# Transposing the attention matrix of a graph layer by DMA instead of by TensorE

## The diff under test

P of layer 0 is no longer transposed by TensorE. ScalarE takes the exponential twice for each half of a row tile, once with a float16 output (the high part, `p_hi`) and once with a float32 output in place; VectorE subtracts to make the float16 low part `p_lo`. Four transposing DMAs for each row tile, SBUF to SBUF, 128 x 1024 float16 each, put both parts into `pT_hi` and `pT_lo` (two slots), issued by SyncE between the loads of the adjacency matrix. The leaky ReLU goes from VectorE to ScalarE (Prelu). The two PSUM banks of the transposes go, and the ring of scores has five banks. The product of a tile is made in two halves of eight blocks, and the order of the small steps changes with it.

```diff
-E_RING = 3
-PT_RING = 3
+E_RING = 5
...
+        p_hi = sb("p_hi", [P, N], F16)
+        p_lo = sb("p_lo", [P, N], F16)
+        pT_hi = sb("pT_hi", [P, 2, NT, P], F16)
+        pT_lo = sb("pT_lo", [P, 2, NT, P], F16)
...
+            def turn_high(t, half):
+                if t >= 2:
+                    sp.wait_ge(pv_made, 2 * (t - 2) + half + 1)
+                sp.wait_ge(p_hi_full, 2 * t + half + 1)
+                sp.dma_start_transpose(pT_hi[:, t % 2, half * NT // 2:(half + 1) * NT // 2, :],
+                                       p_hi[:, half * EDGE_HALF:(half + 1) * EDGE_HALF]).then_inc(pT_full[t % 2][half], 16)
+
+            def turn_low(t, half):
+                sp.wait_ge(p_lo_full, 2 * t + half + 1)
+                sp.dma_start_transpose(pT_lo[:, t % 2, half * NT // 2:(half + 1) * NT // 2, :],
+                                       p_lo[:, half * EDGE_HALF:(half + 1) * EDGE_HALF]).then_inc(pT_full[t % 2][half], 16)
...
+            for t in range(NT):
+                if t > 0:
+                    load_turned_edges(t, 0)
+                turn_high(t, 0)
...
+                if t + 2 < NT:
+                    load_edges(t + 2, 0)
+                turn_low(t, 0)
+                turn_high(t, 1)
+                if t + 2 < NT:
+                    load_edges(t + 2, 1)
+                turn_low(t, 1)
+                if t > 0:
+                    load_turned_edges(t, 1)
...
-            def turn_p(t, c):
...
-                for m in range(TB):
-                    j = TB * c + m
-                    ins = nc.tensor.transpose(pT_ps[:, c % 2, m * P:(m + 1) * P], probs[:, t % 2, j * P:(j + 1) * P], ident[:])
-                ins.then_inc(pT_turned, 1)
...
+            def make_pv(t, half):
+                pe.wait_ge(pT_full[t % 2][half], 32 * (t // 2 + 1))
...
                     make_e(t + 1, 1)
-                turn_p(t, 0)
-                if more:
                     make_e(t + 1, 2)
-                turn_p(t, 1)
-                if more:
+                    if t > 0:
+                        turn_x1(t - 1)
                     make_e(t + 1, 3)
                 if t == NT - 2:
                     turn_first_s()
                 make_pv(t, 0)
...
+                make_pv(t, 1)
...
+            def leaky(t, half):
+                cols = slice(half * EDGE_HALF, (half + 1) * EDGE_HALF)
+                act.wait_ge(masked_full, NB * t + (half + 1) * NB // 2)
+                nc.scalar.activation(probs[:, t % 2, cols], probs[:, t % 2, cols], ACT.Prelu, alpha=ALPHA
+                                     ).then_inc(leaky_full, 1)
+
+            def exponentials(t, half):
+                cols = slice(half * EDGE_HALF, (half + 1) * EDGE_HALF)
+                if half == 0:
+                    act.wait_ge(shift_full, t + 1)
+                act.wait_ge(leaky_full, 2 * t + half + 1)
+                if t > 0:
+                    act.wait_ge(pT_full[(t - 1) % 2][half], 32 * ((t - 1) // 2 + 1))
+                nc.scalar.activation(p_hi[:, cols], probs[:, t % 2, cols], ACT.Exp,
+                                     bias=shift[:, t % 2:t % 2 + 1]).then_inc(p_hi_full, 1)
+                nc.scalar.activation(probs[:, t % 2, cols], probs[:, t % 2, cols], ACT.Exp,
                                      bias=shift[:, t % 2:t % 2 + 1]).then_inc(probs_full, 1)
-
-            def high_pT(t, c):
...
-            def leaky(t, half):
...
-            def low_pT(t, c):
...
+            def low_p(t, half):
+                cols = slice(half * EDGE_HALF, (half + 1) * EDGE_HALF)
+                dve.wait_ge(probs_full, 2 * t + half + 1)
+                if t > 0:
+                    dve.wait_ge(pT_full[(t - 1) % 2][half], 32 * ((t - 1) // 2 + 1))
+                nc.vector.tensor_tensor(p_lo[:, cols], probs[:, t % 2, cols], p_hi[:, cols], ALU.subtract
+                                        ).then_inc(p_lo_full, 1)
```

More of the change, by code:

```diff
@@ L93, in build_dense @@
         first_s = st.first_s
-        pT_hi = sb("pT_hi", [P, PT_RING, BANK], F16)
-        pT_lo = sb("pT_lo", [P, PT_RING, BANK], F16)
+        p_hi = sb("p_hi", [P, N], F16)
+        p_lo = sb("p_lo", [P, N], F16)
+        pT_hi = sb("pT_hi", [P, 2, NT, P], F16)
+        pT_lo = sb("pT_lo", [P, 2, NT, P], F16)
         adj_in = sb("adj_in", [P, 2, EDGE_HALF], I32)
@@ L125, in build_dense @@
         e_ps = ps("e_ps", [P, E_RING, BANK])
-        pT_ps = ps("pT_ps", [P, 2, BANK])
         out_ps = ps("out_ps", [P, BANK])
@@ L163, in build_dense @@
         leaky_full = sem("leaky_full")
+        p_hi_full = sem("p_hi_full")
         probs_full = sem("probs_full")
-        pT_turned = sem("pT_turned")
-        pT_hi_full = sem("pT_hi_full")
-        pT_lo_full = sem("pT_lo_full")
+        p_lo_full = sem("p_lo_full")
+        pT_full = [[sem(f"pT_full{slot}{half}") for half in range(2)] for slot in range(2)]
         pv_made = sem("pv_made")
@@ L232, in load_turned_edges @@
                              ).then_inc(adjT_loaded[half], 16)
[L234 to L243, removed]
@@ L244, in sync_program @@
-            load_turned_edges(NT - 1, 0)
+            def turn_high(t, half):
[8 more added lines that the diff above has]
+                                       p_lo[:, half * EDGE_HALF:(half + 1) * EDGE_HALF]).then_inc(pT_full[t % 2][half], 16)
@@ new lines, in sync_program @@
+            for half in range(2):
+                load_edges(1, half)
+            sp.dma_start(x_all[:], x.rearrange("(t p) c -> p t c", p=P)).then_inc(x_loaded, 16)
+            for half in range(2):
+                load_turned_edges(0, half)
+            for t in range(NT):
+                if t > 0:
+                    load_turned_edges(t, 0)
+                turn_high(t, 0)
+                if t == NT - 1:
+                    sp.wait_ge(first_s_full, 1)
+                    sp.dma_start(s_first, first_s[:]).then_inc(first_s_stored, 16)
+                if t + 2 < NT:
[7 more added lines that the diff above has]
+                    load_turned_edges(t, 1)
@@ L245, in sync_program @@
             sp.wait_ge(first_s_stored, 16)
-            sp.wait_ge(pT_turned, NB * (NT - 1))
             sp.dma_start(probs[:, (NT - 2) % 2, 0:EARLY * P], s_first.rearrange("r n -> (r n)").partition_broadcast(P)
                          ).then_inc(first_s_loaded, 16)
-            load_turned_edges(NT - 1, 1)
             sp.wait_ge(edge_turned_full, 1)
@@ L301, in keep_warm @@
                 for _ in range(n):
-                    nc.tensor.matmul(pT_ps[:, 1, 0:P], ident16[:], ident16[:], start=True, stop=True)
+                    nc.tensor.matmul(e_ps[:, 4, 0:P], ident16[:], ident16[:], start=True, stop=True)
             def make_a():
@@ L365, in make_h3 @@
                 ins.then_inc(h3_made, 1)
-            def turn_p(t, c):
[L368 to L374, removed]
-                for m in range(TB):
-                    j = TB * c + m
-                    ins = nc.tensor.transpose(pT_ps[:, c % 2, m * P:(m + 1) * P], probs[:, t % 2, j * P:(j + 1) * P], ident[:])
-                ins.then_inc(pT_turned, 1)
[L380 to L383, removed]
+            def make_pv(t, half):
+                pe.wait_ge(pT_full[t % 2][half], 32 * (t // 2 + 1))
+                if t == half == 0:
                     pe.wait_ge(h3_lo_full, H3_UNITS)
                     pe.wait_ge(ones_ready, 1)
-                if c == 0 and t > 0:
+                if half == 0 and t > 0:
                     pe.wait_ge(gat_full, t)
[L388 to L391, removed]
+                for j in range(half * NT // 2, (half + 1) * NT // 2):
+                    w_hi, w_lo = pT_hi[:, t % 2, j, :], pT_lo[:, t % 2, j, :]
                     nc.tensor.matmul(out_ps[:, 0:C + 1], w_hi, h3_hi[:, j, :], start=(j == 0), stop=False)
@@ L451, in tensor_program @@
                         make_h3(7)
+                    if makes_y(t) is not None:
+                        make_y(makes_y(t))
                     make_e(t + 1, 1)
-                turn_p(t, 0)
-                if more:
                     make_e(t + 1, 2)
-                turn_p(t, 1)
-                if more:
+                    if t > 0:
+                        turn_x1(t - 1)
                     make_e(t + 1, 3)
@@ L461, in tensor_program @@
                 make_pv(t, 0)
[L462 to L465, removed]
                 if not more:
@@ L468, in tensor_program @@
                     turn_edgeless()
[L469 to L473, removed]
+                if t > 0 and more:
                     make_q(t - 1)
-                make_pv(t, 3)
+                make_pv(t, 1)
+                if not more:
+                    make_q(t - 1)
             keep_warm(58)
@@ L504, in high_h3 @@
                                      ACT.Copy).then_inc(h3_hi_full, 1)
[L506 to L509, removed]
-                                     bias=shift[:, t % 2:t % 2 + 1]).then_inc(probs_full, 1)
-            def high_pT(t, c):
[L513 to L517, removed]
+            def leaky(t, half):
```

(73 more changed lines are left out.)

## The computation

```python
# layer 0
h1, h2, h3 = inp @ W1, inp @ W2, inp @ W3            # (8, 2048, 256) each
e = einsum('bnd,bmd->bnm', h1, h2)                   # (8, 2048, 2048)
e = leaky_relu(e, 0.2)
e = where(adj > 0, e, -1e12)
attention = softmax(e, axis=-1)
x = layernorm(x + relu(einsum('bnm,bmd->bnd', attention, h3)))
# layer 1
q = (x @ W).reshape(B, N, 4, 64)
e = leaky(q . a_src [i] + q . a_dst [j]), masked by adj, softmax over j
x = layernorm(x + elu(einsum('bijh,bjhd->bihd', attn, q)))
```

## Baseline

| | before |
|---|---|
| time, median of 3 | 466.96 us |
| the profiled execution's own time | 466.67 us |
| its span in the profile, slowest core | 464.8 us |
| spans of the 8 cores | 461.4 to 464.8 us |
| TensorE busy | 397.4 us (86%) |
| VectorE busy | 352.9 us (76%) |
| ScalarE busy | 285.3 us (61%) |
| bytes moved by DMA | 45.90 MB |

### Its profile

One profiled execution on the slowest core, in us unless ns is written; L12 is line 12 of the kernel. 1 busy time (PEld: TensorE's weight loads), 2 busy tenths in 40 slices (PEclk: granted clock), 3 DMA queues, 4 the chain that ended last, 5 costly groups with the idle time before them and its releaser, 6 DMA issues.

```text
span 464.8 us, 9685 instructions; the slowest of 8 cores (461.4 to 464.8 us)
## 1 busy us (share of the span) xinstructions
PE 397.4 (86%) x4024; PEld 356.4 (77%) x4024; DVE 352.9 (76%) x801; ACT 285.3 (61%) x326; POOL 33.1 (7%) x49
## 2 busy tenths in 40 slices
PE   5898999999999999999998858678939885988930
PEld 5887888888888888888886758568939874987930
DVE  1696987797877887778874587779867977796764
ACT  2433555544564545545456678989697967996162
POOL 2400000101110011100111100000000000000111
PEclk9999999999999999999998988799968995999985
DMA  7697654576455675456725020020020000000031
GB/s 185 184 258 240 129 142 127 150 180 181 78 147 148 173 178 139 95 151 167 180 59 155 23 94 1 1 92 2 3 90 1 3 1 0 3 1 4 2 120 62
DMA packets 16807, 45.90 MB, mean 99 GB/s; under 512 B 1581, under 2 KB 6906, under 8 KB 16378
## 3 DMA queue, kind: packets, MB, share of 16 engines
q1 hardware_dynamic: 16762, 45.27, 36.3%
HBM read 43.12 MB, written 2.14 MB: 97 GB/s over the span
## 4 chain that ended last, share of the span: by engine, by line
PE 47%; ACT 22%; DVE 20%; DMA 6%; issue 3%; POOL 1%; SPq 1%; POOLq 0%; ACTq 0%; DVEq 0%
PE e_ps L340 17%; ACT masks L1086 16%; PE out_ps L392 6%; PE out_ps L394 6%; PE out_ps L393 6%; PE pT_ps L377 6%; DVE masks L1209 4%; DVE masks L1211 4%; DMA adjT_in<-adj_turned 4%; DMA probs<-xT 3%; PE x_ps L414 2%; PE y_ps L323 2%; DVE v L1241 2%; PE acc L1006 2%; DVE values L1235 1%
## 5 line engine op out<-in xcount | busy, mean ns | idle before, releaser
L1006 PE MATMUL acc<-v,masks 128*128 128x130 f16 x2048 | 136.0, 227 | 35.7 <-DVE masks L1211 27.4
L1006 PEld LDWEIGHTS acc<-v,masks 128*128 128x128 fp8e4 x2048 | 128.7, 101 | 41.2 <-DVE masks L1211 25.8
L1086 ACT ACTIVATE masks<-probs,d_huge 128x2048 fp8e4<-128x2048 f32 (+2 forms) x71 | 124.5, 1821 | 5.2 <-PE acc L1006 5.2
L517 ACT ACTIVATE pT_hi<-pT_ps 128x512 f16<-128x512 f32 x64 | 38.1, 597 | 87.3 <-PE pT_ps L377 87.3
L392 PE MATMUL out_ps<-h_hi,pT_hi 128*128 128x257 f16 x256 | 71.4, 279 | 3.9 <-DVE pT_lo L677 3.9
L394 PE MATMUL out_ps<-h_hi,pT_lo 128*128 128x257 f16 x256 | 70.5, 275 | 0.0
L393 PE MATMUL out_ps<-h_lo,pT_hi 128*128 128x256 f16 x256 | 70.1, 274 | 0.0
L1209 DVE SCALAR_TENSOR_TENSOR masks<-masks,adjT 128x512 int32<-128x512 int32 (+2 forms) x71 | 44.9, 633 | 27.3 <-ACT masks L1086 27.3
L644 DVE CUSTOM_DVE_ANT_0 probs<-e_ps,edge_bias 128x512 f32<-128x512 f32 x64 | 43.7, 686 | 17.1 <-PE e_ps L340 16.0
L340 PE MATMUL e_ps<-xT_hi,y_hi 128*128 128x512 f32 x128 | 54.3, 424 | 0.0
L677 DVE TENSOR_TENSOR pT_lo<-pT_ps,pT_hi 128x512 f16<-128x512 f32 x64 | 44.0, 687 | 11.8 <-ACT pT_hi L517 11.3
(11 more groups left out here) (147 smaller groups left out, 548.6 us busy)
## 6 DMA issues: line engine op xcount, KB each, us to landing
adj_in<-adj SPq DMA_DIRECT2D x32, 512.0 KB, 9.1
adjT_in<-adj_turned SPq DMA_DIRECT2D x32, 512.0 KB, 6.8
probs<-s_rows SPq DMA_DIRECT2D x3, 1024.0 KB, 4.7
probs<-xT SPq DMA_DIRECT2D x4, 512.0 KB, 10.4
x_all<-x SPq DMA_DIRECT2D x1, 2048.0 KB, 14.2
out<-x_all SPq DMA_DIRECT2D x16, 128.0 KB, 1.7
probs<-s_first SPq DMA_DIRECT2D x1, 832.0 KB, 7.1
q<-w SPq DMA_DIRECT2D x2, 256.0 KB, 8.5
```

What stands on the lines that cost most here:

```text
L1006: ins = nc.tensor.matmul(acc[:, i, 2 * m * E:2 * (m + 1) * E], masks[:, n % RING, m, t * P:(t + 1) * P], v[:, h % 2, j, m].rearrange("p l ...
L1086: nc.scalar.activation(masks[:, n % RING, 0, cols], s_all[:, h % 2, cols], ACT.Relu, bias=d_huge[:, h, j:j + 1], scale=HUGE, saturate=Fals ...
```

## Measured

Change in run time: +1.6%.

The changed kernel takes 475.08 us (median of 4 runs, 472.17 to 477.03) against 466.74 us for the kernel before in the same comparison. The ratio is 1.0165, with a 95% interval from 1.0096 to 1.0234: it is slower by 8 us. I had forecast 447 us.

What follows compares the result with a forecast made beforehand. The prediction took TensorE to bound the kernel where the change acts. From 467 us it took 28 us for the transposes of P and added 8 us for queue waits and the start: 447 us, range 436 to 505 us.

Steps and rivals of the forecast that it cites:

- these go away whole: TensorE's transposes of P in layer 0, on the chain of waits: all 28 us of them come off the time.
- TensorE bounds the middle, and the transposes cost 1.7 us a tile: Layer 0, 50 to 230 us: TensorE is always busy; transposes of P take 1.7 us for each of 16 row tiles.
- The engines' new work: Per tile, ScalarE goes from about 7 to 9 us, VectorE loses 2.8 us; both stay below TensorE's 12 us.
- The DMA queue as the doubt and the rival: Layer 0: transposing DMAs of 2.5 us or more add 3 us in each of 16 tiles, 515 us; slower had 0.42.
- 8 us given back for the queue and the start: Waits on the DMA queue and TensorE's starved start were to add 8 us to the time.

## Looking back

### Why the prediction was wrong

**The main cause.** The changed kernel is slower because the new order of TensorE's work puts the transposition of x1 (the normalised rows of the tile before) right behind the third bank of scores and ahead of the fourth. VectorE makes these rows behind the mask of that same third bank, 0.69 us for the mask and 0.41 us for the rows, so TensorE stands still for 1.1 to 1.2 us in each tile: 13 waits and 15.9 us between 60 and 240 us on the slowest core, and 15.1 us on six of the others. With the transposing DMAs left out from the third tile on, moving the transposition of x1 behind the fourth bank took the kernel from 473.3 to 453.9 us, 19.4 us. With all transposing DMAs in, the same move took the 14 middle tiles from 191.2 to 172.3 us on four cores that kept their clock. The waits make up 16 of these 19 us, by 1.1 to 1.2 us in each of 14 tiles; the other 3 us aren't traced to a row. The whole kernel then took 464.4 us at best, against 466.7 us for the kernel before, and 472.7 us in the median of six, with some cores at a lower clock in four of them. The early x1 eats most of the saving of the transposes, and the two ends of layer 0, 12 us longer, then tip the sum.

**The step that failed** was the one that took 28 us off in full, because "these go away whole", and put nothing for a new wait of TensorE. By stages, the middle saved 24 us but for x1, x1 took 19 us back, and the ends cost 12 us where I gave back 8: 7 us longer in the medians of the cores, 8 us in the kernel's time, against 20 us shorter forecast. I checked the busy time of each engine a tile against TensorE's and found that none should bind, and I read the order of the steps only for the path of P. The diff moves x1 too, from between two quarters of the product to among the scores. Before, TensorE had no wait at all between 60 and 240 us, as the fourth bank of scores and a quarter of the product lay between the rows and their use. A sum of busy times can't show such a wait: VectorE was busy 12 to 14 us in 20 and TensorE waited for it. That 475 us lies in the range of 436 to 505 us is luck: its upper part was there for a full DMA queue, which isn't what happened.

**TensorE bounds the middle, and the transposes cost 1.7 us a tile: right.** With x1 turned late and all transposing DMAs in, the 14 middle tiles take 172.3 us, on cores with the full clock, against 196.4 us before: 24.1 us, or 1.72 us a tile. The saving exists, and the order of work gave it away. Two readings were a little off without changing this: a tile took 14.0 us before (196.4 us for 14), where I wrote 13.5, and ScalarE was busy 9.4 to 9.9 us in the three stretches shown, where I wrote 10 to 11.

**The engines' new work: right.** I said about 1.05 us for a leaky ReLU or a half exponential and 1.2 us for a subtraction; they took 1058, 1134 and 1226 ns.

**The DMA queue as the doubt and the rival: wrong as a cause, though a transpose cost more than I allowed.** I put a transposing DMA of 256 KB at 0.8 to 1.6 us, and said that at 2.5 us TensorE would idle and the kernel end at 515 us. It took 2.2 us of the 16 engines by the shares (1.9 us by its own packets), while plain copies of the same bytes took 0.81 us (0.7 us). By that sum, 4 x 2.2 + 6.5 = 15.3 us a tile, the tiles couldn't come faster than every 15 us; with x1 turned late they came every 12.3 us, with no wait above 0.2 us for a transpose on the core read. So the busy times of transposing and loading packets overlap and may not be added as if the queue did one at a time. Leaving out all transposes from the third tile on, with x1 in its early place, gave 1.8 us, less than the spread can tell from nothing. That is with x1 early, where TensorE stands still anyway. With x1 late the four traced cores at full clock show no cost of the transposes in the middle (172.3 us against 171.7 us), but the best whole execution took 464.4 us with them and 453.2 us with those of the first two tiles alone; why isn't known. The Trainium skill, page "DMA: Bandwidth & Descriptors", section "Latency and other measured facts", gives a transposing DMA 261 GB/s where the middle dimension isn't contiguous, and about 350 to 400 GB/s where it is. By the share of the queue this trace shows less than either, 256 KB in 2.2 us or 119 GB/s, beside loads that run at the same time. The measurement decides.

**8 us given back for the queue and the start: too small for this kernel.** The start lost 4.1 us to the first product and 3.7 us more to the second, and the passage to layer 1 lost 3.9 us, 12 us together. Of the first 4.1 us the transposes seem to cost 3.5 us, since nothing covers their way there: without any of them it is 10.7 us from the last score to the first product, with them 14.2 us, and 10.1 us before. (GpSimd's fill of the unused buffers delayed the start of the kernel without them by 6 us, so this isn't a clean measurement.) Of the 3.7 us, the early x1 costs 1.5 to 2.8 us. The 3.9 us at the end are not settled: on the slowest core ScalarE stands 7.9 us for an adjacency load that SyncE issues behind the last transposes, but without transposes from the third tile on the passage is still 28.3 us against 28.8 us. The new order of SyncE's and ScalarE's steps may hold most of it; that order wasn't varied.

### What to carry to other kernels

When work is taken from the engine that bounds a loop, look at each instruction that stays in its list: what does it wait for, and where does that stand in the list of the engine that makes it? The loop could get shorter by 1.7 us a tile, but TensorE asked for rows right behind a bank of scores and VectorE made them behind the mask of that bank, so every tile held a way of 1.1 us from TensorE through VectorE and back that idle time of VectorE couldn't shorten. On an engine that works in order, put each instruction whose input is late behind all the work that is ready; one place in the list was worth 19 us here. The other side, VectorE's making the rows ahead of that mask, wasn't tried. And judge a full-looking queue by who waits for it, not by its busy share: a share of 108% with 3.5 us of waits cost 1.8 us, if anything, while VectorE, busy for two thirds of the time, cost 19 us.

### What was not expected of the hardware

A 128 x 1024 float16 transpose from SBUF to SBUF holds the queue some 2.7 times as long as a plain copy of the same bytes (2.2 against 0.81 us of all 16 engines by the shares, 1.9 against 0.7 us by their own packets). In the changed kernel 58687 packets moved 38.64 MB, while 15762 moved 40.24 MB with plain copies in their place. SyncE is busy 1.22 us with the shortest issue of a transposing DMA and up to 5.04 us with the longest, and 0.56 us, in the median, with that of a plain load.

With x1 turned later, part of the cores had a lower granted clock in most executions. In the profiled one, from 100 to 200 us (cores 1 and 2 of eight):

```profile
core 1: us, PE busy (x) PEld busy (x) DVE busy (x) ACT busy (x) POOL busy (x), PEclk, DMA share, GB/s
100.00:200.00 100.00, 99.33 (x674) 84.14 (x673) 73.32 (x188) 75.53 (x99) 10.36 (x16) 1.00 1.15 248
core 2: us, PE busy (x) PEld busy (x) DVE busy (x) ACT busy (x) POOL busy (x), PEclk, DMA share, GB/s
100.00:200.00 100.00, 100.00 (x596) 84.45 (x595) 65.08 (x164) 66.99 (x86) 8.28 (x13) 0.81 0.95 213
```

Cores 2, 3, 6 and 7 stood at 0.81 in this stretch, and took 466.8 to 470.4 us where the others took 445.0 to 449.7 us. Neither TensorE's full load nor the transposing DMAs explain it by themselves. In the kernel before, TensorE was busy for all of these 100 us on all 8 cores with the clock at 1.00. A mean clock of 0.87 or less on some cores was seen in four of six executions with x1 turned later, in none of four when the transposes were also left out from the third tile on, but in two of six, down to 0.79, when all of them were left out, and in two of fifteen of the kernel before that were measured beside these. What brings it about was not tried further. With all transposes in, the better order of work took 464.4 us at best, so its whole gain was seen in single cores and in no execution.

Two fills of GpSimd, 3.52 us each, held up two VectorE conversions from 1.29 us to 8.16 us together, nearly all of it in the first one (7.57 us). The Trainium skill, page "SBUF — State Buffer", section "Who interferes with whom", tells of a port pair that VectorE, in its faster modes, shares with GpSimd: the one that issues first has it for the whole instruction, and the other is blocked. The trace agrees with the blocking: the conversions run from 21.10 to 29.26 us, across both fills, which end at 28.12 us. It doesn't show who came first, as the blocked conversion is recorded as starting 0.05 us before the first fill (21.10 and 21.15 us), and that the conversion runs in such a mode isn't shown by itself.
